# A four-layer graph network: SiLU in one ScalarE instruction, RMS rows from a repeated column, small layer-norm steps on GpSimd, another order of work

### What does this kernel compute?

```python
def _rmsnorm(h, w, eps=RMS_EPS):
    var = jnp.mean(jnp.square(h), axis=-1, keepdims=True)
    return h * jax.lax.rsqrt(var + eps) * w

neighbor_sum = jnp.einsum('bnm,bmd->bnd', adjacency, x)
agg = epsilon * x + neighbor_sum
h = jnp.einsum('bnd,dh->bnh', agg, W1) + b1          # H = 1024
h = jax.nn.silu(_rmsnorm(h, rms_weight))
out = jnp.einsum('bnh,hd->bnd', h, W2) + b2
```

### What does the change do?

SiLU becomes one ScalarE instruction per hidden tile, in place, with the RMS weight as its scale; the tanh, the VectorE product and the setup that scaled W2 go. The RMS rows come from four 128-column matmuls whose stationary operand is one column of `rrms` repeated 128 times and whose moving operand is the identity; the diagonals go. In every layer norm, the copy, the negated mean and the variance plus epsilon leave VectorE (a small memset stands where the copy stood), and GpSimd computes the last two with two more small operations. ORDER is replaced by another order of the same steps without the diagonal and with SiLU on ScalarE. A wait of the next graph's layer norm now goes by the sum of squares instead of the last gate product.

```diff
@@ -66,26 +66,26 @@
 
 
 ORDER = """
-h.values00:3 a.max70:1 b.flip3c1:3 a.scores30:1 a.max71:1 b.sumsq7:3 h.values01:3 b.norm:2 b.aggl0:2 a.scores31:1
...
-a.values01:0 b.flip3c0:2 b.factors:2 a.scores21:0
+a.scores20:1 a.max51:1 b.aggc1:2 h.spread0:3 a.mask0:1 a.max50:1 b.hid3:2 a.shiftc:1 a.max60:1 a.values00:1 p.sortkh:1
...
+b.aggl1:2 a.values11:1 b.low:3 b.hidc3:2 b.sumsq3:2 a.scores41:1 b.v3c0:3 b.hid6:2 a.exp20:1 p.x1:0 b.hid7:2 a.load0:1
+a.exp30:1 a.scores50:1 b.v3c1:3 a.mask2:1 h.values10:3 a.vmask0:1 a.exp21:1 a.scores51:1 a.vmask1:1 h.values11:3
+a.headc0:1 h.prob0:3 a.scores61:1 a.mask3:1 a.exp31:1 b.sum:2 a.vmask2:1 a.scores60:1 h.head0:3 b.hidc4:2 h.spread2:3
+a.load:0 p.rstd:0 a.vmask3:1 a.values20:1 b.hidc5:2 a.values21:1 h.prob1:3 a.scores70:1 a.exp40:1 a.vmask4:1
+b.spread:2 b.sumsq4:2 h.head1:3 a.exp41:1 h.values20:3 a.vmask5:1 p.flip:0 b.hidc6:2 a.scores71:1 b.ms:2 p.sortql:1
+b.sumsq5:2 h.values21:3 b.hidc7:2 h.prob2:3 a.values30:1 a.div0:1 a.exp50:1 a.values31:1 b.scale0:2 p.q0:0 a.exp51:1
+a.mask4:1 p.q1:0 b.scale1:2 p.k0:0 a.headc1:1 a.vmask6:1 h.spread3:3 a.vmask7:1 p.norm:0 p.k1:0 b.sumsq6:2 a.load1:1
+h.head2:3 p.v0:0 a.exp60:1 p.v1:0 p.flipl:0 h.values30:3 a.exp61:1 b.scale2:2 b.sumsq7:2 h.values31:3 p.qlow:0
+a.exp70:1 a.nat0:0 b.out20:2 h.prob3:3 a.headc2:1 a.nat1:0 b.scale3:2 a.mask5:1 a.putshift:1 b.out21:2 a.exp71:1
+p.klow:0 a.nat2:0 a.div1:1 b.out22:2 p.flipc:0 b.rrms:2 a.nat3:0 a.max00:0 b.silu0:2 b.out23:2 a.max01:0 a.wo0:1
...
+a.scores11:0
 """.split()
 
 
@@ -116,7 +116,8 @@
 
         ident = sb("ident", P, P)
         ones = sb("ones", P, P)
-        minus_half = sb("minus_half", P, T)
+        minus_half, minus_one, ln_eps = (sb(n, P, T) for n in ("minus_half", "minus_one", "ln_eps"))
+        idle_s = sb("idle_s", P, 1)
 
         sel3 = sb("sel3", P, H3, P, dt=f32r)
         u_parts = sb("u_parts", P, N, dt=f32r)
@@ -131,7 +132,6 @@
         rms_s = sb("rms_s", P, KH)
         resw_s = sb("resw_s", P, 1)
         eps_s = sb("eps_s", P, 1)
-        half_rms = sb("half_rms", P, KH)
         att_w = sb("att_w", P, K, P)
 
 
@@ -230,10 +230,10 @@
         weights_in = signal("weights_in", n_loads, 16)
         w_first = signal("w_first", 3, 16)
         w_raw = signal("w_raw", 3 + K, 16)
-        consts = signal("consts", 8)
+        consts = signal("consts", 10)
         late = signal("late", 8)
         c_ident = signal("c_ident")
-        setup = signal("setup", 10)
+        setup = signal("setup", 9)
 
 
         c_x_in = [signal(f"c_x_in{i}", 1, 16) for i in range(2)]
@@ -299,10 +299,8 @@
         b_copied = [signal(f"b_copied{i}", B_FILLS[i]) for i in range(3)]
         b_summed = signal("b_summed", KH - 1)
         b_rrms = signal("b_rrms")
-        b_diag = signal("b_diag")
-        b_norm = signal("b_norm", KH)
-        b_gated = signal("b_gated", KH - 1)
-        b_tanh = signal("b_tanh", KH)
+        b_norm = signal("b_norm", KH - 1)
+        b_gated = signal("b_gated", KH)
         b_top = signal("b_top")
         b_keys = signal("b_keys")
         b_key_exps = signal("b_key_exps", 2)
@@ -523,14 +521,16 @@
             nc.gpsimd.memset(ident[:, :], 0.0).then_inc(consts.sem, 1)
             nc.gpsimd.memset(ones[:, :], 1.0).then_inc(consts.sem, 1)
             nc.gpsimd.memset(minus_half[:, :], -0.5).then_inc(consts.sem, 1)
+            nc.gpsimd.memset(minus_one[:, :], -1.0).then_inc(consts.sem, 1)
+            nc.gpsimd.memset(ln_eps[:, :], LN_EPS).then_inc(consts.sem, 1)
             nc.gpsimd.memset(e_shift[:, 0:1], E_SHIFT).then_inc(consts.sem, 1)
             nc.gpsimd.memset(e_shift[:, 1:2], -E_SHIFT).then_inc(consts.sem, 1)
             nc.gpsimd.memset(sum_o[:, :, :], 0.0).then_inc(consts.sem, 1)
             nc.gpsimd.memset(sum_sq[:, :, :], 0.0).then_inc(consts.sem, 1)
-            pool.wait_ge(consts.sem, 7)
+            pool.wait_ge(consts.sem, 9)
             nc.gpsimd.affine_select(out=ident[:, :], in_=ident[:, :], compare_op=ALU.not_equal, fill=1.0, base=0,
                                     pattern=[[-1, P]], channel_multiplier=1).then_inc(consts.sem, 1)
-            pool.wait_ge(consts.sem, 8)
+            pool.wait_ge(consts.sem, 10)
 
             def late_consts(g, par):
                 if first(g):
@@ -552,11 +552,15 @@
                 return nc.gpsimd.tensor_tensor(out_ap, in_ap, minus_half[:, 0:n], ALU.pow)
 
             def rstd(s, g):
+                pool.wait_ge(*lns[s]["mv"].upto(g, 1))
+                mean, var, rs = ln[s]["mv"][:, :, 0], ln[s]["mv"][:, :, 1], ln[s]["rs"][:, :, 0]
+                ve = ln[s]["ve"]
+                nc.gpsimd.tensor_tensor(ve[:, :, 1], mean, minus_one[:, :], ALU.mult)
+                nc.gpsimd.tensor_tensor(ve[:, :, 0], var, ln_eps[:, :], ALU.add).then_inc(lns[s]["ve"].sem, 1)
                 pool.wait_ge(*lns[s]["ve"].upto(g, 1))
-                power(ln[s]["rs"][:, :, 0], ln[s]["ve"][:, :, 0], T).then_inc(lns[s]["rs"].sem, 1)
+                power(rs, ve[:, :, 0], T).then_inc(lns[s]["rs"].sem, 1)
                 pool.wait_ge(*lns[s]["rs"].upto(g, 1))
-                nc.gpsimd.tensor_tensor(ln[s]["sh"][:, :, 0], ln[s]["ve"][:, :, 1], ln[s]["rs"][:, :, 0],
-                                        ALU.mult).then_inc(lns[s]["sh"].sem, 1)
+                nc.gpsimd.tensor_tensor(ln[s]["sh"][:, :, 0], ve[:, :, 1], rs, ALU.mult).then_inc(lns[s]["sh"].sem, 1)
 
             def add_o(g, par):
 
@@ -774,14 +778,15 @@
                                          bias=b1_s[:, t:t + 1]).then_inc(b_copied[p].sem, 1)
                 return f
 
-            def b_tanhs(n):
+            def b_silu(n):
                 def f(g):
                     for t in (2 * n, 2 * n + 1):
-                        act.wait_ge(*b_norm.upto(g, t + 1))
-                        if t >= RING:
-                            act.wait_ge(*b_gated.upto(g, t - RING + 1))
-                        nc.scalar.activation(hsq[:, t % RING, :], hid[:, t, :], ACT.Tanh,
-                                             scale=half_rms[:, t:t + 1]).then_inc(b_tanh.sem, 1)
+                        if t < KH - 1:
+                            act.wait_ge(*b_norm.upto(g, t + 1))
+                        else:
+                            p, c = b_unit(V_RB)
+                            act.wait_ge(*b_copied[p].upto(g, c + 1))
+                        nc.scalar.activation(hid[:, t, :], hid[:, t, :], ACT.Silu, scale=rms_s[:, t:t + 1]).then_inc(b_gated.sem, 1)
                 return f
 
             def b_agg(j):
@@ -801,7 +806,7 @@
             def b_normalise(g):
                 if not first(g):
 
-                    act.wait_ge(*b_copied[b_unit(V_RB)[0]].upto(g.plus(-1), b_unit(V_RB)[1] + 1))
+                    act.wait_ge(*b_summed.upto(g, 0))
                 normalise("b", g, b_h, x_mid)
 
             def b_norm3(g):
@@ -832,14 +837,14 @@
                 "p.khigh": a_high(1, U_K, k_high), "p.vc": a_v, "a.shiftc": a_shift,
                 **{f"a.exp{h}{q}": a_exp(h, q) for h in range(H1) for q in range(2)},
                 **{f"b.aggc{j}": b_agg(j) for j in range(K)},
-                **{f"b.hidc{t}": b_hid(t) for t in range(KH)}, **{f"b.tanh{n}": b_tanhs(n) for n in range(4)},
+                **{f"b.hidc{t}": b_hid(t) for t in range(KH)}, **{f"b.silu{n}": b_silu(n) for n in range(4)},
                 **{f"b.flip3c{j}": b_copy(V_HT, d_hT, j) for j in range(K)}, 
                 **{f"a.headc{n}": a_head(n) for n in range(H1 // 2)}, "b.exps": b_exps})
 
 
         @block.vector
         def _(dve):
-            dve.wait_ge(consts.sem, 8)
+            dve.wait_ge(consts.sem, 10)
             nc.vector.tensor_copy(bank[0][:, 0:P], ident[:, :]).then_inc(c_ident.sem, 1)
 
             def split_low(g, par):
@@ -854,16 +859,10 @@
                     i = nc.vector.bn_stats(out=ln[s]["st"][:, t, :], in_=src[:, t, :])
                 i.then_inc(lns[s]["st"].sem, 1)
                 dve.wait_ge(*lns[s]["st"].upto(g, 1))
-
-
-                nc.vector.tensor_copy(ln[s]["ve"][:, :, 1], ln[s]["st"][:, :, 1])
+                nc.vector.memset(idle_s[:, :], 0.0)
                 for t in range(T):
                     i = nc.vector.bn_aggr(out=ln[s]["mv"][:, t, :], in_=ln[s]["st"][:, t, :])
                 i.then_inc(lns[s]["mv"].sem, 1)
-                dve.wait_ge(*lns[s]["mv"].upto(g, 1))
-                mv, ve = ln[s]["mv"], ln[s]["ve"]
-                nc.vector.tensor_scalar(ve[:, :, 1], mv[:, :, 0], -1.0, None, ALU.mult)
-                nc.vector.tensor_scalar(ve[:, :, 0], mv[:, :, 1], LN_EPS, None, ALU.add).then_inc(lns[s]["ve"].sem, 1)
 
             def eye(g, par):
                 if first(g):
@@ -927,18 +926,13 @@
                              (2, low_hT), (3, c_stats), (1, split_low)])
 
             dve.wait_ge(weights_in.sem, n_loads * 16)
-            nc.vector.tensor_scalar(half_rms[:, :], rms_s[:, :], 0.5, None, ALU.mult).then_inc(setup.sem, 1)
+            nc.vector.memset(att_w[:, :, :], 0.0).then_inc(setup.sem, 1)
```

(60 more changed lines are left out.)

### Where does the old version spend its time?

How to read it: one execution, slowest core, us unless ns; L and a number is a source line. 1 busy time by engine, 2 the same in 40 slices (tenths; PEclk the granted TensorE clock), 3 DMA queues, 4 the chain that set the end, 5 groups by cost and what they waited for, 6 DMA issues and landing times.

```text
span 3981.4 us, 59075 instructions
## 1 busy us (share of the span) xinstructions
PE 3629.7 (91%) x19042; PEld 2673.9 (67%) x19042; DVE 3180.7 (80%) x5637; ACT 2016.3 (51%) x3047; POOL 1473.9 (37%) x981
## 2 busy tenths in 40 slices
PE   6999478999999999999999999999999999999986
PEld 6888345666776666666676666666666766666665
DVE  6777556888888888888888888888888888888752
ACT  4665145555555555555555555555555555555430
POOL 4666233333333333333333333333333333333310
PEclk9999688999999999999999999999999999999986
DMA  8888322222222222222222222222222222222200
GB/s 286 305 309 300 93 64 64 66 67 68 56 53 59 60 69 59 63 69 69 69 69 69 69 69 69 69 69 63 69 63 52 56 57 69 62 59 69 53 16 11
DMA packets 188254, 341.08 MB, mean 86 GB/s; under 512 B 20784, under 2 KB 56496, under 8 KB 188208
## 3 DMA queue, kind: packets, MB, share of 16 engines
q1 hardware_dynamic: 188208, 340.49, 29.8%
HBM read 188.89 MB, written 50.33 MB: 60 GB/s over the span
## 4 chain that ended last, share of the span: by engine, by line
PE 76%; DVE 13%; ACT 4%; issue 3%; DMA 2%; SPq 1%; POOL 1%; DVEq 0%; ACTq 0%; POOLq 0%
PE bank L1514 12%; PE bank L1463 12%; PE obank L1396 9%; PE bank L1250 9%; PE pair L1250 7%; PE bank L1424 6%; PE pair L1380 5%; PE bank L1482 3%; PE bank L1490 3%; PE pair L1357 3%; DVE p3T L1199 3%; DVE minus_max L1047 2%; DVE diag L1113 2%; DMA pT<-in_adjT 2%; PE obank L1282 2%
## 5 line engine op out<-in xcount | busy, mean ns | idle before, releaser
L615 POOL TENSOR_TENSOR pT<-pT,node_edge 128x1024 f32<-128x1024 f32 x256 | 596.0, 2328 | 700.8 <-ACT pT L703 697.6
L1047 DVE TENSOR_REDUCE minus_max<-pair 128x2 f32<-128x1024 f32 x512 | 604.0, 1216 | 118.7 <-PE pair L1357 118.7
L1036 DVE TENSOR_TENSOR pT<-pT,node_edge 128x1024 f32<-128x1024 f32 x256 | 412.3, 1613 | 283.2 <-ACT pT L703 281.0
L703 ACT ACTIVATE pT<-pair 128x1024 f32<-128x1024 f32 x512 | 514.0, 1025 | 201.3 <-PE pair L1380 134.7
L1514 PEld LDWEIGHTS bank<-v,p3T 128*128 128x128 f32 x4096 | 509.1, 199 | 48.6 <-DVE p3T L1199 22.5
L1514 PE MATMUL bank<-v,p3T 128*128 128x65 f32 x4096 | 505.0, 280 | 19.0 <-DVE p3T L1199 18.9
L552 POOL TENSOR_TENSOR d_rs<-d_ve,minus_half 128x4 f32<-128x4 f32 x32 | 32.2, 1008 | 1263.4 <-DVE d_ve L866 1263.4
L1396 PE MATMUL obank<-pT,v 128*64 128x512 f32 x2048 | 478.0, 609 | 3.7 <-POOL pT L615 1.6
L1463 PE MATMUL bank<-w_s,hid 128*128 128x256 f32 x2048 | 479.9, 388 | 0.5 <-DVE hid L1129 0.5
L1463 PEld LDWEIGHTS bank<-w_s,hid 128*128 128x128 f32 x2048 | 382.9, 192 | 78.2 <-issue 22.1
L645 ACT ACTIVATE p3T<-x,d_sh,d_rs 128x256 f32<-128x256 f32 x128 | 66.3, 588 | 696.3 <-POOL d_sh L558 696.3
(11 more groups left out here) (190 smaller groups left out, 6413.8 us busy)
## 6 DMA issues: line engine op xcount, KB each, us to landing
pT<-in_adjT SPq DMA_DIRECT2D x64, 512.0 KB, 5.5
a_at<-in_adjT SPq DMA_DIRECT2D x64, 512.0 KB, 3.4
k_parts<-high_parts SPq DMA_DIRECT2D x256, 128.0 KB, 2.4
q_parts<-high_parts SPq DMA_DIRECT2D x256, 128.0 KB, 3.2
b_at<-in_adjT SPq DMA_DIRECT2D x64, 512.0 KB, 4.3
hid<-in_x SPq DMA_DIRECT2D x32, 512.0 KB, 4.6
x_res<-hid SPq DMA_DIRECT2D x32, 512.0 KB, 5.3
pre_bn<-hsq SPq DMA_DIRECT2D x32, 512.0 KB, 4.3
```

What stands on the lines that cost most here:

```text
L615: nc.gpsimd.tensor_tensor(half, half, node_edge[:, 0:2, :], ALU.mult).then_inc(a_masked[0].sem, 1)
L703: nc.scalar.activation(dst, pair[p][:, :, :], func, **more).then_inc(a_copied[p].sem, 1)
L1036: nc.vector.tensor_tensor(half, half, node_edge[:, 2:4, :], ALU.mult).then_inc(a_masked[1].sem, 1)
L1047: nc.vector.tensor_reduce(minus_max[:, t * H1 + 2 * two_heads:t * H1 + 2 * two_heads + 2], pair[p][:, :, :], AX.X, ALU.max, negate=True).t ...
```

### How fast was the old version?

| | before |
|---|---|
| time, median of 3 (lowest to highest) | 3986.97 us (3984.61 to 3997.61) |
| profiled execution: its time, its span | 3983.2 us, 3981.4 us |
| granted TensorE clock, mean | 0.945 of full speed |
| TensorE matmul busy | 3629.7 us, 91% |
| VectorE busy | 3180.7 us, 80% |
| ScalarE busy | 2016.3 us, 51% |
| GpSimd busy | 1473.9 us, 37% |

### What happened to the run time?

The edit saved 0.85% of the run time.

The changed kernel takes 3956.91 us (median of 4, 3954.45 to 3958.05), the kernel before 3989.64 us beside it: a ratio of 0.9915 (95% interval 0.9897 to 0.9934), or 33 us less. The forecast had been 90 us less.

A forecast was written before the change was run, and what follows sets the result against it. The prediction took TensorE as the limit, idled mostly by VectorE. Waits of 46 us (diagonal) and 53 us (maxima) gave 99 us, less about 9: 3987 - 90, about 3897 us, range 3830 to 3965 us.

The forecast's parts named there:

- The diagonal's wait goes, 46 us.: TensorE's wait for the diagonal before the spread: should go nearly whole, 46 us, the spread now following the GpSimd power directly.
- Half of TensorE's waits for the row maxima, which VectorE computes, go, 53 us.: TensorE's 106.7 us of waits for VectorE's row maxima: half counted as won, 53 us, because VectorE reaches them earlier.
- 250 us less on VectorE.: VectorE loses gate product (161.8 us), diagonal (83.9 us) and small layer-norm steps: about 250 us, nearly 8 us per graph.
- Table loads are free.: ScalarE changes tables twice per graph: 64 loads at 1.28 us, 82 us on an engine with half its time free.
- 9 us off for GpSimd's longer chain and loads in front of something wanted.: About 9 us taken off the 99 us gain for GpSimd's longer layer-norm chain and table loads before something wanted.
- The way to a slower kernel, the second product waiting for eight SiLU.: Second product waits behind eight SiLU and a table load on ScalarE: 5 us more per graph, near 4050 us; slower 0.08.
- TensorE's idle time, about 180 us: TensorE from 550 to 3700 us, busy 2970 of 3150 us: at most about 180 us of idleness can be won there.

### Why was the prediction wrong in its sum, and which of its parts were right?

The main cause of the measured outcome: the new code is worth about 76 us, and the new order of steps takes about 42 of them back. With the order of before and all the rest of the change the kernel took 3901.81 us, 0.9808 of the time before (0.9792 to 0.9825), and with the new order 3956.91 us, 0.9915 (0.9897 to 0.9934); the two intervals do not meet. Over 18 regular turns TensorE waited 60.2 us with the old order and 81.9 with the new one, and stood at half clock for 61.4 and 133.1 us. The forecast priced the new order at nothing.

That its 90 us lie near the 76 us of the code is partly luck. The forecast was made of waits, 99 us, less 9. With the old order the two waits that it named shrank by only 62.8 us (the diagonal's from 46.1 to 0.7, the one for the maxima from 106.7 to 89.3); besides, the time at half clock fell from 105.8 to 61.4 us over 18 turns, which the sum did not hold at all.

Point by point:

- *The diagonal's wait goes, 46 us.* Right as a wait: TensorE's 46.1 us before the spread became 0.6 us. As time it was too much: the repeated column alone gained 34 us. Over 18 regular turns it took away 25.7 us of waits, and TensorE's products took 10.9 us longer, while the time at half clock rose from 105.8 to 153.6 us.
- *Half of TensorE's waits for the row maxima, which VectorE computes, go, 53 us.* This step failed. In the changed kernel they rose from 106.7 to 128.5 us; with the same code in the old order they fell to 89.3, a third of what was forecast. The reason given was that VectorE would reach the maxima earlier, and it left out that the new order also changes what TensorE asks for, and when: it puts a block of scores ahead of the product with `att_w`. In the old order this product, of 3.4 us, ran while VectorE finished the maxima, and the block behind it did not wait; in the new order the block waits, 1.65 us in one turn and 0.73 in the next. The new order also moves VectorE's conversion of the edge mask (two halves of 0.7 us each) into the stretch before TensorE's first product with the masked scores (`pT`), where TensorE then waits 0.5 us in each turn; in an execution with the block and the mask halves put back this wait was gone. Putting only the block back gained nothing (0.9936 of the time before): the wait for the maxima shrank by 21.9 us over 18 turns, and 21.7 us came up at the next points. This points to VectorE's work in the whole stretch as the limit, and not a single step; beyond that one execution this was not tested.
- *250 us less on VectorE.* It was 298 us over the whole span: the small layer-norm steps, which the forecast added with a few us, took off 70 us by themselves (VectorE busy 3111.8 us with the column alone, 3042.3 with them as well). It is also a poor measure of the gain, which was 76 us at best. In the old order the column gained 34 us, the small steps on top of it about 23 more, and the fused SiLU on top of both about 21 more (0.9918, 0.986 and 0.9808 of the time before). That the small steps count because they stand ahead of the maxima fits the traces, where the wait for the maxima fell from 45.5 to 38.9 us over 18 turns; it was not tested apart.
- *Table loads are free.* Right. ScalarE made 64 loads of 1.283 us for the change from the exponentials to SiLU and back, 82.2 us in all, and with a tanh in its place, which makes none of them, the kernel took 0.9926 of the time before, no less than with SiLU. The page "ScalarE: Activation LUTs" of the Trainium skill (section "What ACT_TABLE_LOAD costs") gives the same 1283 ns for the load, and adds about 1380 ns of drain for each switch of tables. The trace agrees on the load and shows no drain here: in ScalarE's timeline of the changed kernel the load begins as the copy ahead of it ends, and the first SiLU as the load ends.

```profile
2096.76 1.02 ACT L734 ACTIVATE hT<-pair 128x1024 fp32r<-128x1024 f32 x1
2097.79 1.28 ACT L789 ACT_TABLE_LOAD   x1
2099.09 1.34 ACT L789 ACTIVATE hid<-hid,rms_s 128x512 f32<-128x512 f32 x2
```

- *9 us off for GpSimd's longer chain and loads in front of something wanted.* In 18 regular turns no wait of TensorE is put down to GpSimd or to a table load.
- *The way to a slower kernel, the second product waiting for eight SiLU.* It did not come: over the whole span TensorE was idle 0.0 us in front of that product.
- *What the sum left out* is the clock. It took TensorE's idle time, about 180 us, for the most that could be won, but its busy time moved too. Over 18 regular turns the mean granted clock was 0.97 before, 0.96 in the changed kernel, and 0.98 with the old order; the time at half clock, that is at 1.2 GHz, was 105.8, 133.1 and 61.4 us, and the busy time for nearly the same work 1792.7, 1797.0 and 1780.2 us. Of the 36.4 us that separate the new order from the old one over 18 turns, 19.5 are idle time and 16.9 are busy time. In the changed kernel the clock stood at half for at least 6.4 and 9.8 us in two neighbouring turns. The first of these stretches began 0.2 us into the last of three waits (2.16, 0.69 and 1.65 us), the second 0.5 us behind a single wait of 2.15 us, with two more (0.69 and 0.73 us) inside it. With the old order it began in the last of three waits (1.95, 0.69 and 0.69 us) and lasted 3.0 to 4.0 us.

Still open is what sets where in the waits the clock falls, and with it how long it stays at half. With the block of scores and the mask halves both put back, one execution took 3895.1 us at a mean clock of 0.956, and its trace shows the short waits and 102.4 us a turn; four others of the same program took about 3941 us, at a mean clock of 0.938. So executions of one and the same program differed by 45 us, with their clock, which is as much as the whole loss to the new order. The order of steps as a whole is shown to be the cause of the lost 42 us, in four executions of each order, all alike; no smaller set of steps is, and how much of the 42 us would remain at an equal clock is not shown.

### What carries over to other kernels?

Work taken from a busy engine is worth only what it takes off the bottleneck's waits and, as here, off its time at a lower clock. So price each piece at the wait it stands in front of, and price a changed order as a change of its own: the same code gained 76 us in the old order and 33 in the new one. Where one engine holds back another over a whole stretch, moving a single step may only move the wait, as it did here. Test the parts alone before a new order is laid over them, and compare waits and busy time of the bottleneck together, for the same number of turns.

### What was not expected of the hardware?

Waits cost more than their own length. In 18 regular turns TensorE had no wait over 2.6 us, yet at a cluster of three waits its clock fell to half once in every turn, in some turns behind the first wait alone (2.15 us), and the four matmuls with `att_w` took 3.4 to 3.8 us there. With the diagonal gone and nothing else changed, 25.7 us fewer waits gave 14.8 us, since the time at half clock rose from 105.8 to 153.6 us; with the fused SiLU in the old order, 3.5 us fewer waits came with 18.6 us less busy time, since it fell from 143.4 to 61.4 us. Between these two kernels, with nearly the same waits (63.7 and 60.2 us in 18 turns), the difference was 20 us, nearly all of it in how fast the products ran. Fewer waits are therefore no sure sign of less time at half clock; both have to be read.
